# First image of a two-layer convolution kernel: five taps on VectorE, and the turned pixels copied by ScalarE

### What does this kernel compute?

```
x = conv(sx, w_down, strides 2x2, padding 1, groups 256)   # 2 input channels and 9 taps per output channel
xx = x[0].reshape(c, h * w); xs = (xx - mn) / (mx - mn)    # first image only
labels = kmeans(xs)                                        # 10 iterations, 8 clusters
v5 = cluster means of x; mu, var = gmm_fit(v5)             # 10 iterations, per image
gate = sigmoid(...)[:, slabel]
out0 = bilinear_up_x2((gate * x + x) repeated 2x * w_up) + sx
out = out0 + relu6(bn(w_fuse @ relu6(w_guide @ mean(out0))))   # layer 1
```

### What was edited?

In the first image VectorE makes the tap (0, 2) too and TensorE one tap fewer. `take_turn` for the pieces 0 to 25 moves from the middle of VectorE's taps to ScalarE, ahead of its sums of the inputs; the last six pieces stay on VectorE. The tap (0, 2) reads the halo row, so VectorE waits for it.

```diff
-DVE_TAPS = ((1, 1), (1, 2), (2, 1), (2, 2))
-PE_TAPS = ((0, 1), (0, 2), (1, 0), (2, 0), (0, 0))
+DVE_TAPS = ((1, 1), (1, 2), (2, 1), (2, 2), (0, 2))
+PE_TAPS = ((0, 1), (1, 0), (2, 0), (0, 0))
...
+            def take_turn(q):
+                act.wait_ge(km_t, q + 1)
+                if q >= 2:
+                    act.wait_ge(km_g, q - 1)
+                act.activation(xT[:, q % 2, :], ps[:, PS_T + q % 2, 0:TILES * P], ACT.Copy)
+                act.drain().then_inc(km_c, 1)
+
             act.wait_ge(pads_ready, 1)
             for g in range(STEPS):
+                for q in range(4 * (g // 2 - 1) + 2 * (g % 2) - 2, 4 * (g // 2 - 1) + 2 * (g % 2)):
+                    if q >= 0:
+                        take_turn(q)
                 sum_inputs(g)
                 take_conv(g)
                 next_input(g)
...
                 if lo == 0:
                     dve.wait_ge(x_in[t], 16 * (g // 2 + 1))
+                    if g == 0:
+                        dve.wait_ge(pads_ready, 1)
+                    if g >= 2:
+                        dve.wait_ge(halo, g - 1)
                     if g >= 2:
                         dve.wait_ge(conv_ps, g - 1)
...
                 for g in range(STEPS):
-                    s, t = g // 2, g % 2
-                    q = 4 * (s - 1) + 2 * t
-                    dve_taps(g, 0, 2)
-                    if q >= 2:
-                        take_turn(q - 2)
-                        take_turn(q - 1)
-                    dve_taps(g, 2, 4)
+                    dve_taps(g, 0, len(DVE_TAPS))
                     if g >= 1:
                         strip_range(g - 1)
```

### What did one profiled run look like?

How to read it: one execution, slowest core, us unless ns; L and a number is a source line. 1 busy time by engine, 2 the same in 40 slices (tenths; PEclk the granted TensorE clock), 3 DMA queues, 4 the chain that set the end, 5 groups by cost and what they waited for, 6 DMA issues and landing times.

```text
span 2151.8 us, 29280 instructions
## 1 busy us (share of the span) xinstructions
PE 1945.5 (90%) x9326; PEld 1027.5 (48%) x9326; DVE 1312.4 (61%) x3215; ACT 1405.2 (65%) x1952; POOL 245.7 (11%) x380
## 2 busy tenths in 40 slices
PE   6989899999999999999999999999999999767763
PEld 2344333454454545445545445554545445555552
DVE  6875454566547664566546764567546664887663
ACT  6662255577766777667757676676767675666893
POOL 0000001011111111111111111111111111000000
PEclk9998799999999999999999999999999999777897
DMA  6652276699999999999999999999999999999999
GB/s 255 237 232 105 111 309 249 253 420 422 422 425 414 422 422 424 424 422 424 423 422 419 419 421 424 417 420 421 425 414 417 425 422 413 394 357 351 418 426 387
DMA packets 119064, 808.33 MB, mean 376 GB/s; under 512 B 11904, under 2 KB 20096, under 8 KB 28800
## 3 DMA queue, kind: packets, MB, share of 16 engines
q1 hardware_dynamic: 84096, 538.02, 60.3%
q10 hardware_dynamic: 34816, 268.44, 30.9%
HBM read 537.99 MB, written 268.44 MB: 375 GB/s over the span
## 4 chain that ended last, share of the span: by engine, by line
PE 30%; DVE 22%; DMA 16%; ACT 15%; DVEq 9%; issue 5%; ACTq 1%; SPq 0%
PE ps L592 17%; DMA xin<-x 11%; ACT junk L461 9%; DVE xres L1212 7%; PE ps L777 6%; DVEq L1217 6%; ACT xres L540 4%; DVE prod L855 2%; DVE odds L868 2%; DVE spare L1212 2%; DMA out<-spare 2%; DMA out<-xres 2%; DMA out<-xin 1%; PE ps L611 1%; ACT spare L540 1%
## 5 line engine op out<-in xcount | busy, mean ns | idle before, releaser
L592 PE MATMUL ps<-xin,taps 128*64 128x512 f32 (+1 forms) x4352 | 1064.7, 626 | 33.5 <-DMA xin<-x 14.4
L777 PE MATMUL ps<-interp,pairs 128*128 128x256 f32 x2048 | 514.1, 408 | 73.4 <-ACT pairs L530 42.7
L592 PEld LDWEIGHTS ps<-xin,taps 128*64 128x64 f32 x4352 | 298.0, 136 | 569.5 <-issue 566.2
L1212 DVE SCALAR_TENSOR_TENSOR xres<-ps,scale,xres 128x1024 f32<-128x1024 f32 x356 | 444.8, 1280 | 150.5 <-PE ps L777 84.7
L461 ACT ACTIVATE junk<-xin 128x2048 bf16<-128x2048 f32 x256 | 487.8, 1905 | 19.3 <-ACTq L493 9.3
L777 PEld LDWEIGHTS ps<-interp,pairs 128*128 128x128 f32 x2048 | 407.2, 204 | 154.9 <-ACT pairs L530 57.0
L540 ACT ACTIVATE xres<-xres,shift 128x2048 f32<-128x2048 f32 x178 | 346.8, 1996 | 8.5 <-DMA xres<-x 3.6
L472 ACT ACTIVATE conv<-ps 128x512 f32<-128x512 f32 x128 | 76.6, 599 | 325.1 <-PE ps L592 294.7
L420 POOL TENSOR_TENSOR interp<-cst 128x1024 f32<-128x1024 f32 x98 | 184.4, 1902 | 382.3 <-PE ps L777 376.2
L530 ACT ACTIVATE pairs<-ps 128x512 f32<-128x512 f32 x256 | 138.7, 593 | 82.2 <-ACTq L493 52.8
L1212 DVE SCALAR_TENSOR_TENSOR spare<-ps,scale,spare 128x1024 f32<-128x1024 f32 x116 | 144.7, 1280 | 77.1 <-PE ps L777 55.4
(11 more groups left out here) (189 smaller groups left out, 1239.8 us busy)
## 6 DMA issues: line engine op xcount, KB each, us to landing
xin<-x ACTq DMA_DIRECT2D x128, 2048.0 KB, 13.7
xres<-x SPq DMA_DIRECT2D x160, 1024.0 KB, 16.6
out<-xres SPq DMA_DIRECT2D x160, 1024.0 KB, 15.0
spare<-x SPq DMA_DIRECT2D x46, 1024.0 KB, 18.1
out<-spare SPq DMA_DIRECT2D x46, 1024.0 KB, 14.6
xin<-x SPq DMA_DIRECT2D x18, 1024.0 KB, 14.7
out<-xin SPq DMA_DIRECT2D x18, 1024.0 KB, 16.8
xres<-x SPq DMA_DIRECT2D x18, 960.0 KB, 11.7
```

Of the source, the lines that this page charges most:

```text
L592: mm = pe.matmul(dst[:, :, 1:] if kx == 0 else dst, taps[:, 2 * t + i, ALL_TAPS.index((ky, kx)), :], tap_input(t, i, ky, kx), start=n == 0 ...
L777: mm = pe.matmul(ps[:, PS_UP + m // 2, (m % 2) * 2 * W:(m % 2 + 1) * 2 * W], pairs[:, m, :], interp[:, 2 * m:2 * m + 2, :].rearrange("c r ...
L1212: m = dve.scalar_tensor_tensor(dst, up[:, at], scale[:, b % 2, 2 * t + i:2 * t + i + 1], dst, ALU.mult, ALU.add)
```

### How long did it take before?

| | |
|---|---|
| Profiled execution | 2153.7 us, its span 2151.8 us |
| Busy over the span | PE 90%, VectorE 61%, ScalarE 65%, GpSimd 11% |
| First 100 us of the span | PE 77.04 us busy, VectorE 74.77, ScalarE 66.55; granted clock 0.98; DMA 248 GB/s |
| 500 to 600 us | PE 97.50 us busy, VectorE 59.73, ScalarE 69.80; granted clock 1.00; DMA 422 GB/s |
| Taps on VectorE, first image (96 and 32 instructions) | 749 ns one, and 483 ns for the first tap's |
| `take_turn` copy, first image (32) | 424 ns one |

### What happened to the run time?

Run time stayed within half a per cent, up by 0.39%.

The changed kernel is slower. In the comparison made with the change, 19 executions each, the median is 2161.0 us (2154.41 to 2169.88) against 2153.2 before (2145.88 to 2159.48): ratio 1.0039, 95% interval [1.0029, 1.0048], about 8.4 us. A later comparison of the same kernel (12 executions against 23) gave 2155.69 against 2152.36 us, ratio 1.0017 [1.0004, 1.0030], about 3.7 us. So the cost is real, and its size is known only as some 4 to 8 us.

The account below looks back on a forecast made before the run. A loop of load, VectorE's taps, TensorE's add and ScalarE's take, 17.04 us per two steps, bounds the first image. Six passes add 1.8 us, first steps 1.3: 2154.93 + 3 is 2158 us, between 2152.5 and 2165.

Parts of the forecast that it names:

- the class called likeliest, within 0.3%: Whole kernel: time within 0.3% of before, chance 0.70, against 0.06 for faster and 0.24 for slower by over 0.3%.
- its starting point, 2154.93: Whole kernel: the time in us before the change, to which the forecast added some 3 us.
- the first steps: First image, steps 0 and 2: no copies to lose, VectorE's five taps end later than TensorE's; some 1.3 us together.
- TensorE's saved tap: First image, TensorE: loses about 0.94 of 4.7 us, but already waits for VectorE, so it buys only a longer wait.
- The size per pass: First image's loop, VectorE: copies of 1.16 us go, a 1.46 us tap comes; about 0.3 us longer, 1.8 over six passes.
- ScalarE was in time on the chain: First image, ScalarE: two copies, about 1.2 us, fit idle 2.61 us (1.46 in shorter steps) ahead of taking the sum.
- its slower scenario: First image: TensorE's longer idle time lowers the clock, or ScalarE comes late; 1 us a step would give 2170 us.

### Why was the prediction right, and what it left out?

The forecast was 2158 us, slower by 3, most likely within 0.3%. The time was 2161.0 against 2153.2 us in the first comparison (1.0039 [1.0029, 1.0048]) and 2155.69 against 2152.36 in the second (1.0017 [1.0004, 1.0030]). The direction was right. The forecast 3 us are under half of the first result (8.4) and close to the second (3.7); the class called likeliest, within 0.3%, holds for the second alone. That 2158 lies so near to 2161.0 is in part luck: its starting point, 2154.93, was 1.7 us above the 2153.2 measured beside the change.

**The main cause, shown by each half alone: a fifth tap costs VectorE more than the two copies gave it back.** With the tap alone moved to VectorE the kernel took 1.0068 of before [1.0050, 1.0086], 14.6 us more; with the copies alone moved to ScalarE it took 0.9979 [0.9967, 0.9992], 4.5 us less. Both act on the same chain: a load of 7.2 us, VectorE's taps, TensorE's add of VectorE's sum, ScalarE's take of the result, and the next load into the same buffer. A pass of it, two steps, takes 17.08 us in the mean before, 15.8 to 15.9 with the copies alone moved, 19.8 in the mean with the tap alone moved, and 17.1 to 17.5 with both, wherever neither clock nor load disturbed it. In the first trace of the changed kernel the first image ends 7.8 us later, and this cause is 3.3 of them: 1.8 in the first steps, 1.25 in five passes and 0.2 behind them, where the forecast had 3.1. The rest is 2.4 us of slow adds and 2.0 of late loads. The tap alone costs more than VectorE's work for it, because its copies, still among the taps, then waited 7.8 us for TensorE instead of 0.9.

**That TensorE's saved tap is worth nothing was right.** With that tap left out and nothing else changed, the kernel took 1.0000 of before [0.9982, 1.0018], and the last sum of the first image was taken at 146.57 us instead of 146.73. TensorE only waited longer for VectorE's sum, 2.56 us instead of 1.49.

**The size per pass was right.** The prediction set 1.16 us of copies against 1.46 us of taps, 0.3 more. Measured from VectorE's first tap to the add it is 6.92 against 6.67 us, 0.25 more. It was counted for six passes, 1.8 us; five passes and what follows them gave 1.25 + 0.2. The tap that came in is of the dear kind: an operation with two tensor inputs at 749 ns for 512 elements a partition, where the first tap, with one, takes 483 and a copy of 256 elements from PSUM 424. The Trainium skill, page "VectorE: DVE Perf Modes", section "The perf-mode tier table", has float32 `tensor_scalar` out of SBUF at twice the rate of `tensor_tensor`, because the second tensor takes a read port. Its table has no row for `scalar_tensor_tensor`, which this kernel uses; the two rows of this trace agree in direction, with 1.55 instead of 2.

**The first steps were a little too small.** They have no copies to lose, and 1.3 us was forecast for them, from VectorE's fifth tap ending 0.5 us behind TensorE's last in step 0 and alike in step 2, which is 1.0 and not 1.3. VectorE started step 4 1.8 and 1.9 us later in the two traces of the changed kernel: the add came 1.1 us later in step 0 and 1.9 in step 2. In all four traces with five taps on VectorE from the start step 4 began at 46.99 to 47.29 us, in the three with four taps in all steps at 44.84 to 45.52. An attempt to take this back, with the old split in the first three steps, did not: TensorE's taps of the first step took 7.21 us instead of 6.29, and step 4 began 1.75 us late all the same.

**ScalarE was in time on the chain, as forecast.** In the first trace of the changed kernel it waited 1.6 to 3.1 us ahead of the sum in the even steps from 4 on, which carry the chain, and started 0.05 us or less behind the add. In three odd steps it had no idle time left and took the sum 0.1 to 0.3 us late, which cost 0.1 us at the last one. Its copies take 0.38 us each.

**Left out of the sum: the granted clock.** The prediction had it only in its slower scenario, at 1 us a step. It fell in both traces of the changed kernel: three adds of 1.86, 1.98 and 1.78 us in the first, three of 1.57, 1.50 and 1.97 in the second, where all adds of before from step 3 on take 1.08. That is 2.4 us in the chain of the first trace and 1.3 in that of the second, whose add of 1.57 us was not on it. Idle time ahead of the add does not decide alone: three adds followed 3.04 us of it and took 1.98, 1.78 and 1.08 us. The Trainium skill, page "TensorE: Matmul & The Clock Gate", section "What's actually happening", says that the throttled state is the default and activity releases it; the trace agrees, with a granted clock of 0.50 from 72 to 75 us behind 3.04 us of idle TensorE. The same section of the Trainium skill notes that the number of slow matmuls at a kernel's start differs from run to run. Here the place differs too: the low level hit steps 4, 6 and 8 in one trace and 3, 8 and 10 in the other. With matmuls into an unused bank ahead of the wait the clock stayed at 1.00 and the last sum of the first image was taken 2.9 us sooner, but 1.2 of them went again in eight slow matmuls behind it, and the kernel still took 1.0038 of before [1.0024, 1.0052]. With such matmuls and the old split in the first three steps it took 1.0015 [1.0001, 1.0030], beside 1.0017 for the changed kernel in the same comparison. So the clock's share is shown inside the stage, and not in the time. It does not follow from a tap less on TensorE either: that alone, with VectorE as it was, left the clock at 1.00. It fell in all three traces that have both less matmul work and a longer step (two of the changed kernel, one with the tap alone moved). With the longer step and the matmul work of before it fell once, to 0.83 from 55 to 65 us, and no add was slow.

**Also outside the sum: late loads.** Two loads on the chain landed 1.2 and 0.8 us late in the changed kernel's trace, none in that of before. Such landings (7.5 to 9.3 us instead of 7.2) are in every other trace too, the faster kernel's among them, so they are not laid to the change; they make a comparison of two single traces uncertain by about 2 us. Without them the first image lost 5.8 us in the first trace of the changed kernel and about 4.2 in the second.

What stays open: whether the cost is nearer 4 or 8 us, how much of the device time is the clock's, and why single loads land late.

### What carries over to other kernels?

When work moves between engines, sum what each gains and loses on the chain that closes the loop, not over the engines: here the engine that lost work already waited, and the one in the chain swapped 1.2 us for 1.5. A bundle of two moves can hide that one half is good and the other bad; price each half alone, as the copies alone were the faster kernel. And TensorE, relieved of matmuls while the step gets longer, can lose its clock just before a short matmul that others wait for: 1.98 us instead of 1.08 here.

### What did the runs show of the hardware that was not expected?

- The clock held at 1.00 from 50 to 145 us with TensorE busy 75.31 of 95 us (idle 2.56 and 1.1 us ahead of alternate adds), and fell to 0.93 and 0.92 in the mean in the two traces of the changed kernel (idle up to 3.04 us ahead of the adds). The same 3.04 us went ahead of adds of 1.98, 1.78 and 1.08 us.
- Four matmuls that took 1.08 us at the upper level took 1.98 at the lower, and the eight behind them 2.93 instead of 1.57.
- TensorE's first taps, 20 matmuls, took 6.29, 6.66 and 7.21 us in three kernels with the same instructions there; the view gives a granted clock of 1.00 for these stretches all the same.
- In the first image a load of 2 MB on the chain landed in 7.0 to 7.4 us mostly, and in single cases in up to 9.26. In the case of 8.38 us the next load went out only after it had landed.
